# Values of a small attention as three rounded-fp32 products of 96 unpadded columns

### What does this kernel compute?

```python
e = emb_table[x + offsets]                 # B=2048 rows, F=24 fields, E=128, fp32
att = e
for l in range(3):                         # H=2 heads of dh=64
    Q, K, V = att @ Wq[l], att @ Wk[l], att @ Wv[l]      # each split into 2 heads
    probs = softmax(einsum('bfhd,bghd->bhfg', Q, K))     # 24 x 24 for each row and head
    out = einsum('bhfg,bghd->bfhd', probs, V)
    att = out + att
att_out = att.reshape(B, F * E) @ final_w
h = relu(relu(e.reshape(B, F * E) @ W1 + b1) @ W2 + b2)
return sigmoid(att_out + sigmoid(h @ W3 + b3))
```

### Which lines change?

`wv_sb` of layers 0 and 1 is split once into `wv_high` and `wv_low` (rounded fp32) ahead of the loop. The values product becomes three rounded products in PSUM (high by high, high by low, low by high) over the `high` and `low` tiles of the keys product, where the 24 fields are not padded: 96 columns are loaded for four batch rows, and the results have 96 partitions. `values` and `blocks` get 96 partitions, and each block DMA writes 24 partitions instead of 32. The cast that refills `high` waits for the values product of two steps ago instead of its keys product. The branch for `HALVES`, which is empty, is taken out.

```diff
+    QF = QB * F
...
+        wv_high = sb("wv_high", [P, LASTL, E], f32r)
+        wv_low = sb("wv_low", [P, LASTL, E], f32r)
...
-        values = sb("values", [P, 2, JT, E])
+        values = sb("values", [QF, 2, JT, E])
...
-        blocks = [sb(f"blocks{lay}", [P, 2 if lay in HALVES else QB, G, Q]) for lay in range(LASTL)]
+        blocks = [sb(f"blocks{lay}", [QF, QB, G, Q]) for lay in range(LASTL)]
...
                 for q in range(QB):
-                    r = slice(q * Q, (q + 1) * Q)
-                    at_block = q % 2 if lay in HALVES else q
-                    sp.dma_start(blocks[lay][r, at_block, :, :], probsT[r, lay, :, :]).then_inc(blocks_done[lay], 16)
+                    sp.dma_start(blocks[lay][q * F:(q + 1) * F, q, :, :],
+                                 probsT[q * Q:q * Q + F, lay, :, :]).then_inc(blocks_done[lay], 16)
...
                 for jt in range(part * TV, (part + 1) * TV):
-                    last = nc.tensor.matmul(
-                        values_ps[:, (jt % TV) * E:(jt % TV + 1) * E],
-                        inputs[lay][:, p, jt * QB:(jt + 1) * QB, :].rearrange("p b f -> p (b f)"),
-                        wv_sb[:, lay, :], start=True, stop=True)
+                    for n, (in_part, w_part) in enumerate(((high, wv_high), (high, wv_low), (low, wv_high))):
+                        last = nc.tensor.matmul(
+                            values_ps[0:QF, (jt % TV) * E:(jt % TV + 1) * E],
+                            in_part[:, k % 2, jt * QF:(jt + 1) * QF],
+                            w_part[:, lay, :], start=(n == 0), stop=(n == 2))
...
                 if there(i2, k2):
-                    act.wait_ge(keys_done[at(k2)[0]], count(i2, k2) * H)
+                    if at(k2)[0] == LASTL:
+                        act.wait_ge(keys_done[LASTL], count(i2, k2) * H)
+                    else:
+                        act.wait_ge(values_done[at(k2)[0]], count(i2, k2) * 2)
...
                 nc.scalar.copy(values[:, lay, part * TV:(part + 1) * TV, :].rearrange("p t e -> p (t e)"),
-                               values_ps[:, :]).then_inc(values_copied[lay], 1)
+                               values_ps[0:QF, :]).then_inc(values_copied[lay], 1)
...
+            act.wait_ge(loaded, N_LOADED)
+            nc.scalar.copy(wv_high[:], wv_sb[:, 0:LASTL, :]).then_inc(wv_split, 1)
...
+            nc.vector.tensor_tensor(wv_low[:], wv_sb[:, 0:LASTL, :], wv_high[:], ALU.subtract).then_inc(wv_split, 1)
```

More of the change, by code:

```diff
@@ L53, in attention_recommender_kernel @@
     HALF = PS * F // 2
+    QF = QB * F
     CH = 512
     LASTL = L - 1
-    HALVES = ()
     PAGE_FILL = 0
@@ L157, in attention_recommender_kernel @@
         m_copied = sem("m_copied")
+        wv_split = sem("wv_split")
         w3_done = sem("w3_done")
@@ L355, in out_product @@
                 for jt in range(JT):
[L356 to L359, removed]
-                                last = nc.tensor.matmul(
[L361 to L370, removed]
+                    c, t = jt // TV, jt % TV
+                    for h in range(H):
+                        last = nc.tensor.matmul(
+                            out_ps[h * DH:(h + 1) * DH, c, t * QF:(t + 1) * QF],
+                            values[:, lay, jt, h * DH:(h + 1) * DH],
+                            blocks[lay][:, :, h * JT + jt, 0:F], start=True, stop=True)
                 last.then_inc(out_done[lay], 1)
@@ L528, in _ @@
             pe.wait_ge(m_high, L + 1)
+            pe.wait_ge(wv_split, 2)
             for i in range(3):
@@ L720, in add_out @@
                 dve.wait_ge(out_done[lay], count(i, k))
[L721 to L734, removed]
+                nc.vector.tensor_tensor(
+                    inputs[lay + 1][:, p, :, 0:F].rearrange("p (c b) f -> p c b f", c=2),
+                    out_ps[:, :, 0:HALF].rearrange("p c (b f) -> p c b f", f=F),
+                    inputs[lay][:, p, :, 0:F].rearrange("p (c b) f -> p c b f", c=2),
+                    ALU.add).then_inc(att_done[lay], 1)
             def low_part(i, k):
@@ L820, in _ @@
                                         ALU.subtract).then_inc(m_copied, 1)
+            dve.wait_ge(loaded, N_LOADED)
+            dve.wait_ge(wv_split, 1)
+            nc.vector.tensor_tensor(wv_low[:], wv_sb[:, 0:LASTL, :], wv_high[:], ALU.subtract).then_inc(wv_split, 1)
             for i in range(3):
```

### Where does the old version spend its time?

One profiled execution on the slowest core, in us unless ns is written; L12 is line 12 of the kernel. 1 busy time (PEld: TensorE's weight loads), 2 busy tenths in 40 slices (PEclk: granted clock), 3 DMA queues, 4 the chain that ended last, 5 costly groups with the idle time before them and its releaser, 6 DMA issues.

```text
span 1260.3 us, 58004 instructions
## 1 busy us (share of the span) xinstructions
PE 1198.9 (95%) x24799; PEld 1083.5 (86%) x24799; DVE 896.6 (71%) x1565; ACT 875.5 (69%) x1459; POOL 377.1 (30%) x424
## 2 busy tenths in 40 slices
PE   5689999999999999999999999999999999999975
PEld 4688888998898898899888889889988988988974
DVE  3466777777777777777777777777777777777754
ACT  4567677677677777767767777777776777777743
POOL 6433232233233233223323323322332332331000
PEclk9899999999999999999999999999999999999988
DMA  3121121121112112112211211211211121121110
GB/s 79 48 59 47 46 58 42 48 56 50 46 50 57 41 48 58 42 50 54 52 44 50 56 40 50 58 42 48 56 48 48 50 56 42 48 58 37 28 24 10
DMA packets 42683, 60.61 MB, mean 48 GB/s; under 512 B 18432, under 2 KB 20120, under 8 KB 42652
## 3 DMA queue, kind: packets, MB, share of 16 engines
q1 hardware_dynamic: 30364, 34.96, 11.8%
q0 software_dynamic: 12288, 25.19, 7.0%
HBM read 26.53 MB, written 0.01 MB: 21 GB/s over the span
## 4 chain that ended last, share of the span: by engine, by line
PE 90%; DVE 3%; DMA 2%; SPq 2%; issue 2%; ACT 1%; ACTq 0%; DVEq 0%
PE keys_ps L425 33%; PE values_ps L445 18%; PE out_ps L367 15%; PE scores_ps L381 12%; PE values_ps L405 3%; PE out_ps L460 3%; PE out_ps L399 2%; DMA blocks<-probsT 2%; SPq L291 2%; PE values_ps L417 2%; DVE probsT L758 1%; DVE probs L751 0%; DVE row_sum L747 0%; DMA b_sb<-in_L_rec_b_dram 0%; DVE low L739 0%
## 5 line engine op out<-in xcount | busy, mean ns | idle before, releaser
L322 POOL DMA_INDIRECT rows<-in_L_rec_emb_table_dram,ids_now x384 | 366.7, 955 | 718.3 <-PE out_ps L460 617.9
L615 ACT COPY keys<-keys_ps 128x768 f32<-128x768 f32 x384 | 307.8, 801 | 237.7 <-PE keys_ps L425 236.1
L445 PE MATMUL values_ps<-wv_sb,input 128*128 128x128 f32 x2048 | 283.7, 282 | 0.0
L445 PEld LDWEIGHTS values_ps<-wv_sb,input 128*128 128x128 f32 x2048 | 257.4, 192 | 21.4 <-ACT values L591 21.4
L425 PE MATMUL keys_ps<-high,mT_high 128*128 128x384 f32 x768 | 234.5, 387 | 5.6 <-DVE low L739 5.6
L367 PE MATMUL out_ps<-blocks,values 128*64 128x96 f32 x4096 | 200.0, 250 | 34.5 <-DMA blocks<-probsT 33.2
L367 PEld LDWEIGHTS out_ps<-blocks,values 128*64 128x64 f32 x4096 | 178.4, 138 | 61.1 <-issue 54.1
L709 DVE TENSOR_REDUCE row_max<-scores_ps 128x16 f32<-128x384 f32 x192 | 107.1, 558 | 142.0 <-PE scores_ps L381 141.9
L425 PE MATMUL keys_ps<-high,mT_low 128*128 128x384 f32 x768 | 197.4, 339 | 0.0
L425 PE MATMUL keys_ps<-low,mT_high 128*128 128x384 f32 x768 | 197.3, 339 | 0.0
L739 DVE TENSOR_TENSOR low<-input,high 128x768 fp32r<-128x768 f32 x192 | 182.0, 948 | 3.4 <-ACT high L582 3.4
(11 more groups left out here) (88 smaller groups left out, 923.9 us busy)
## 6 DMA issues: line engine op xcount, KB each, us to landing
blocks<-probsT SPq DMA_DIRECT2D x512, 64.0 KB
rows<-in_L_rec_emb_table_dram,ids_now POOLq DMA_INDIRECT x384, 2.5
w_sb<-in_L_rec_W_dram SPq DMA_DIRECT2D x1, 384.0 KB
x_int<-in_r_x_dram SPq DMA_DIRECT2D x1, 192.0 KB, 2.4
wq_sb<-in_L_rec_Wq_dram SPq DMA_DIRECT2D x1, 192.0 KB
wk_sb<-in_L_rec_Wk_dram SPq DMA_DIRECT2D x1, 192.0 KB
wv_sb<-in_L_rec_Wv_dram SPq DMA_DIRECT2D x1, 192.0 KB
cst<-consts_dram SPq DMA_DIRECT2D x1, 145.5 KB, 3.0
```

Of the source, the lines that this page charges most:

```text
L322: nc.gpsimd.indirect_dma_start(out=rows[:, s * GPS + k, :], out_offset=None, in_=emb_table, in_offset=bass.IndirectOffsetOnAxis(ap=ids_now ...
L445: last = nc.tensor.matmul(values_ps[:, (jt % TV) * E:(jt % TV + 1) * E], inputs[lay][:, p, jt * QB:(jt + 1) * QB, :].rearrange("p b f -> p ...
L615: nc.scalar.copy(keys[:, h, :, :].rearrange("p b f -> p (b f)").rearrange("p (c n) -> p c n", c=2), keys_ps[:, h, :, 0:HALF]).then_inc(key ...
```

### How long did it take before?

| | before |
|---|---|
| median of 3 runs | 1263.96 us (1260.72 to 1264.47) |
| profiled execution | 1262.25 us, span 1260.3 us |
| PE busy | 1198.9 us (95%), 24799 matmul records |
| PE weight loads | 1083.5 us (86%) |
| DVE / ACT / POOL busy | 71% / 69% / 30% |
| mean granted TensorE clock | 0.99 |
| chain that ended last | PE 90%; DVE 3%; DMA 2%; SPq 2%; issue 2%; ACT 1% |
| of it, values product (L445) | 18% |
| values product, PE busy | 283.7 us in 2048 records |
| out product (L367), PE busy | 200.0 us in 4096 records |

### What was expected?

TensorE was taken to set the time, with 90% of the chain that ended last. Longer values parts, less the hidden ScalarE wait, add 0.11 to 0.25 us over 128 steps, 14 to 32 us, giving 1282 us (1230 to 1308).

### Did it help?

The edit cost 4.0% of the run time.

The changed kernel takes 1313.51 us (median of 4 runs, 1312.33 to 1315.48) beside 1264.22 us before; the ratio is 1.0397 with a 95% interval of 1.0380 to 1.0414. That is 49.3 us more, where 18 were forecast.

The account below looks back on a forecast made before the run.

Parts of the forecast that it names:

- The side: Sign of the whole kernel's change: slower, given a chance of 0.58, against 0.35 for faster and 0.07 for no change.
- the smaller block transfers lie off the path: Block DMAs feeding the out product: their smaller size was claimed to leave the kernel's time unaffected, so no term.
- mechanism: Values product: loads of 96 columns, some 80 ns, outlast the 60 ns stream, so records take 84 to 90 ns.
- The cost of the values product: Values stages: net 0.11 to 0.25 us more per step, over 128 steps 14 to 32 us.
- twelve full records: One part of the values product: twelve records of 84 to 90 ns, 1.01 to 1.08 us, 0.12 to 0.19 more.
- its wait for ScalarE's copy: Second values part: loads idle 0.17 us for the first part's copy; a longer first part should hide about 0.13.
- rounded fp32 loses its rate on short streams: Rival, values product: no one-pass rate at 128 columns, part 2.66 us, some 450 us more; called less likely, no own chance.
- loads run at the stream's pace: Strongest rival, values product: records 60 to 66 ns, part 0.72 to 0.79 us, about 1238 us; faster had chance 0.35.

### Why was the prediction wrong?

The forecast was 1282 us (1230 to 1308); the kernel took 1313.5. The side was right, but only 10 of the 49 us more came in the way that was forecast.

**The main cause is a term that was left out.** The prediction said that the smaller block transfers lie off the path. They set a good part of it: the chain that ended last has 16% in the issue and flight of DMAs, where it had 4%. With 24-partition transfers alone in the old kernel the time went from 1265.1 to 1309.4 us (+44.2); with 32-partition transfers put back into the changed kernel it was 1275.3 instead of 1313.5. A copy of 24 partitions holds SyncE's queue for 0.72 us where one of 32 holds it 0.51 to 0.59, so the last of four starts 0.47 us later and the last packet of the set ends 0.55 us later (4.06 against 3.51 us after the first issue); most of the delay is the issues'. All four out products in a turn of the loop pay for it, by 0.48, 0.24, 0.59 and 0.11 us. These are TensorE's times a turn, each stage from the end of the stage before it to its own, waits within it, averaged over twenty turns in the middle of the trace:

| us per turn (32 turns) | values | out | all else | turn |
|---|---|---|---|---|
| before | 7.60 | 6.36 | 23.12 | 37.08 |
| changed | 7.95 | 7.34 | 23.29 | 38.58 |
| changed, transfers of 32 partitions | 7.95 | 6.19 | 23.36 | 37.50 |
| before, transfers of 24 partitions | 7.60 | 7.77 | 23.08 | 38.45 |
| changed, 64 columns loaded | 6.51 | 8.26 | 23.31 | 38.08 |

Narrow transfers alone add 1.41 us a turn to the out product, 45 us in 32 turns, the whole of that run's loss, and leave the rest as it was. The chance could be read before the change: in the old kernel the out product already waited 33.2 us for blocks in 42 places, so blocks that land later could be expected to cost time there. "Fewer bytes" was taken for "not slower", and no row on the issue or on this wait was looked at.

The Trainium skill, "DMA: Bandwidth & Descriptors", section "Why a DMA increments its semaphore by 16 and not by 1", says that such a copy uses the largest number of DMA engines up to 16 that divides the slowest dimension, and that the issuing sequencer writes the rest of the semaphore's 16 itself. By that 24 partitions go over 12 engines, 16 and 32 over 16. The traces agree: packets under 512 B fell from 18432 to 16384, which is 4 fewer for each of 512 transfers, and stayed at 18432 with copies of 16 partitions, which were issued as fast as those of 32 (1261.9 us for the kernel). With 28, 24, 20 and 8 partitions, 14, 12, 10 and 8 engines by the same rule, they were 15872, which is the 20 fewer that it gives for each of 128 sets. That the extra write is what takes the added 0.13 us or more was not shown; copies of 28, 24, 20 and 8 partitions took 0.76, 0.73, 0.72 and 0.65 us, so the issue doesn't get longer with the number of engines left out.

**The values product was forecast rightly in its mechanism.** Rounded-fp32 records of 96 loaded and 128 streamed columns are bound by their weight load: one starts every 85 ns (84 to 90 were forecast), and a part that follows without a wait takes 0.99 us instead of 0.89. With 64 columns loaded instead of 96 it was 61 ns, with 64 streamed instead of 128 still 85. The Trainium skill, "TensorE: Matmul & The Clock Gate", section "LDWEIGHTS (loading the stationary operand)", gives a load as its columns over 1.2 in ns, which makes 80 ns of 96 columns as an estimate; the 85 ns agree, with some 5 on top.

**The cost of the values product was mis-sized**, 14 to 32 us against 10.1 measured (interval 7 to 14) with the transfers of 32 partitions put back. A part was put at twelve full records, 1.01 to 1.08 us, but it takes 0.99, as its second record starts only 0.05 us after the first. So the first part of a step grew by 0.10 us, and the second shrank from 1.01 to 0.99, as its wait for ScalarE's copy went (21.4 us of idle loads fell to 3.4, which was forecast). That is 0.09 us a step, where 0.11 to 0.25 was forecast, 0.35 a turn and 11 us in all. What is left nearly cancels: with wide transfers the out product, which had been waiting for its blocks, gives back 0.17 us a turn, and the other stages take 0.24 more, 0.17 of it the keys products; why they do isn't shown. The two costs of the change hide each other in part: 10 and 44 us apart, 49 together. With narrow transfers alone the out product takes 7.77 us a turn, and with the longer values product ahead of it 7.34.

**The rivals.** That rounded fp32 loses its rate on short streams (a part of 2.66 us, 450 us more) didn't happen: 128 columns streamed in records of 61 ns once the load was short enough. That loads run at the stream's pace (60 to 66 ns a record, 1238 us) didn't either: it was 85 ns.

### What carries over to other kernels?

Look up the issue time and the DMA engine count before a copy in a tight chain changes shape: a copy of 24 partitions is slower than one of 32, and where the padding rows are zeros and land on zeros, copying them is the cheaper way (38 us here). For a three-pass rounded-fp32 product with short streams count the loaded columns, not the passes: here 12 loads of 96 columns replaced 8 of 128, 1152 columns instead of 1024 or 1.13 times as many, and a part took 0.99 instead of 0.89 us, 1.11 times as long. And a stage made faster gives back little where the next one waits for a transfer: 46 us off the values product took 15 us off the kernel.

### What did the runs show of the hardware beyond that?

A copy of 8 partitions (16 KB) is issued slower, 0.65 us, than one of 32 partitions (64 KB), 0.51 to 0.59. The load of a rounded-fp32 operand takes the time of a plain-fp32 one, 190 and 192 ns for 128 columns. Rounded fp32 streams at 0.45 ns a column (384 columns in 173 ns). How fast plain fp32 streams is not shown by the values product: its records of 128 loaded and 128 streamed columns start every 111 ns, and the loads alone would take 109 by an estimate of 0.85 ns a column (110 ns for a load of 32 columns, 192 for one of 128). So the old product may have been bound by its loads too.
